# One hybrid layer on eight cores: order of the first convolution tile, attention's channels by tile, two filler products between the head sums

## The chip, the cores and the metric

The kernel runs on the 8 cores of one Trainium2 chip, as one program with its own data on each core. No core talks to another. The metric is the device time of the slowest core, in microseconds; lower is better. In the text PE is TensorE, DVE is VectorE, ACT is ScalarE, POOL is GpSimd and SP is SyncE. "Span" is the time from a core's first to its last instruction.

## The reference, cut to what matters

```python
x = x + mamba(layernorm(x))       # x: (4, 512, 128); 8 heads, state 64, 4 conv taps, 256 inner channels
x = x + experts(layernorm(x))     # 8 experts, 2 chosen for each token
x = x + attention(layernorm(x))   # sequence and batch swap roles: 16 heads of 8, over the 4 rows of the batch
x = x + experts(layernorm(x))

# the beginning of mamba, where the change's first half lies
h = rms(hidden) * g_in
proj = h @ W_in.T                              # z, x, B, C, dt
x = silu(conv4(x) + conv_b)                    # depthwise, 4 taps, causal
# attention, where its second half lies
q, k, v = x @ in_proj.T + bias                 # each 128 channels
attn = softmax(<q/|q|, k/|k|> * exp(min(logit_scale, cap)))
o = (attn @ v * head_scale) @ out_w.T + out_b
```

## The kernel before, in words

A core owns 64 positions of each of the 4 sequences (256 tokens, two tiles of 128, `NOWN = 2`) and computes the mamba states of everything ahead of them for itself, so its 16 token tiles (`NT`) hold a whole window. Everything stays in SBUF; after the loads at the start there is no transfer until the two stores of the result.

Each engine has one block of code, and the order in it is written out by hand: nothing is scheduled by a program. Engines meet at semaphores (`wait_ge` and `then_inc`). A float32 product that must be exact is made of three products of rounded halves: leading by leading, leading by trailing, trailing by leading (`product`, L1130). HI and LO are the two halves of an operand; a leading half is a rounding copy by ACT, a trailing half is a subtraction by DVE.

The beginning. PE spreads the four taps over the partitions, two products into `convA` and `convB` (L1219 to 1222). DVE multiplies W_x by them, half of the taps at a time, into `wtap` (L787 to 792). ACT rounds each half (`rounded_taps`, L516) and DVE makes the trailing half (`trailing_taps`, L802). Meanwhile ACT and DVE normalize the token tiles, PE transposes them (`turn`, L1141, into `turnA` and `turnB`), ACT rounds the result (L525 and `rounded`, L527), and DVE makes its trailing half (`trailing_halves`, L796, and `trailing`, L751). The convolution of a token tile is 12 products of 256 columns, 4 taps by 3 (`conv_tile`, L1170). Ahead of the first stand 4 filler products (`keep_busy`, L1241) and three waits (`stateEven<-ident` in the trace). PE then makes the tiles in pairs (`PAIRS`), with small products for the step sizes between the taps (`step_size`, L1155).

What else hangs on the beginning: ACT's copy `hown` (L538) waits for DVE's second `trailing_halves`; behind it on ACT stand six copies (L543), a rounding of W_B, four copies of constants and the softplus of the own tiles' step sizes (L568); DVE makes the rates `laR` of it (L828 to 831); POOL multiplies them into `A2` (L417 to 423, four products, `A` in the trace); and PE needs the last of them for its second product at L1262, which is written ahead of the pairs 3 to 7 of the convolution.

Attention. `turn_rows` (L1394) transposes the two normalized tiles with filler products ahead of each; ACT copies them to `aT`, 128 columns each (L695); POOL doubles them into `aT2` (L482) when both are there. PE has four filler products, waits for both tiles, and makes k and q, each one product of 256 columns (`channels`, L1493), then two of the four blocks of v (`values`, L1502). ACT squares and copies k (L697, L699) and squares q; DVE copies q and multiplies q by k (`prod`, L1078). PE sums the squares by head (L1514, L1518; semaphore `head_psum` 1), makes the other two blocks of v, and sums `prod` by head, 8 instructions for each of two tiles (L1527; `head_psum` 2), with 3 and 4 filler products ahead of them. Behind `head_psum` 1 DVE and ACT make the reciprocal lengths (L1084 to 1097, ends with `rqk`); the softmax begins at L1099 (`sc`) when `rqk` and `head_psum` 2 are there.

Experts (L1400, called twice): `share(q)` (L1433) spreads the experts' weights over the partitions, DVE's `gate_shares(q)` (L1001) waits for it, `down(q)` (L1441) makes the output.

## Time and profile before

| what | value |
|---|---|
| time, median of 3 runs | 118.44 us (117.9 to 118.87) |
| the profiled execution's own time | 116.24 us |
| its span on the slowest core (core 5) | 114.5 us |
| spans of cores 0 to 7 | 113.5, 113.5, 113.3, 113.5, 112.9, 114.5, 114.1, 112.3 us |
| mean granted clock of TensorE | 1.000 on seven cores, 0.999 on core 7 |
| PE, share of the span | 92%, weight loads 84% |
| DVE, ACT, POOL | 63%, 48%, 30% |

The profile is of one execution, taken on all cores; its page is that of core 5. Times in it count from the core's first instruction. The profiled execution is 1.74 us longer than the span, and 2.2 us below the median of the runs. Ends of matmuls are modelled, so PE's idle time is read best where the next weight load (PEld) starts. An fp32 product is printed as two instructions.

### The profile page before, as it was taken

What the parts mean: (1) busy time and instruction counts of PE and PEld (TensorE: products, weight loads), DVE (VectorE), ACT (ScalarE), POOL (GpSimd) and SP (SyncE); (2) the same over time, 40 slices, a digit from 0 to 9 for tenths busy, and PEclk for the clock granted to TensorE, in tenths of its full rate; (3) what the DMA queues carried; (4) which work ended last, traced back from release to release, by engine and by line L of the source; (5) the groups of instructions that cost most, each with busy time, mean ns of one, the idle gap of its engine ahead of it and who ended that gap; (6) DMA issues with size and microseconds to landing.
All of it is one profiled execution on the core that took longest, in us unless ns stands there. A gap on an engine that the chain in (4) does not pass through costs nothing.

```text
span 114.5 us, 2361 instructions; the slowest of 8 cores (112.3 to 114.5 us)
## 1 busy us (share of the span) xinstructions
PE 105.8 (92%) x892; PEld 96.6 (84%) x892; DVE 72.0 (63%) x220; ACT 55.1 (48%) x127; POOL 34.4 (30%) x68
## 2 busy tenths in 40 slices
PE   0949999999999999999999899999999969999991
PEld 0319899999999998999888698899989968888991
DVE  0369599679381954904655964698626684666962
ACT  0309469952458952027325353998025011159900
POOL 6983145599508050003300150014140000300320
PEclk9999999999999999999999999999999999999999
DMA  2859996000000000000000000000000000000001
GB/s 60 92 110 315 315 287 230 0 0 3 3 0 6 0 0 0 6 0 0 0 6 0 0 0 6 0 0 0 3 0 6 0 0 0 0 0 6 0 0 46
DMA packets 2255, 4.29 MB, mean 37 GB/s; under 512 B 538, under 2 KB 1218, under 8 KB 2116
## 3 DMA queue, kind: packets, MB, share of 16 engines
q1 hardware_dynamic: 1936, 4.04, 12.8%
q8 instruction: 7, 0.11, 0.4%
q10 hardware_dynamic: 308, 0.10, 0.4%
q14 instruction: 4, 0.03, 0.1%
HBM read 4.01 MB, written 0.13 MB: 36 GB/s over the span
## 4 chain that ended last, share of the span: by engine, by line
PE 82%; DVE 7%; DMA 6%; issue 1%; ACT 1%; ACTq 0%; DVEq 0%
PE convA L1133 10%; PE stateEven L1214 10%; PE convB L1133 9%; DMA cols<-in_cols 6%; PE convC L1133 5%; PE stateEven L1206 4%; PE stateOdd L1445 3%; PE small L1445 3%; PE turnA L1133 3%; PE turnB L1133 2%; PE stateOdd L1206 2%; PE convC L1344 2%; PE stateOdd L1133 2%; PE small L1165 2%; PE convB L1527 1%; PE small L1128 1%
## 5 line engine op out<-in xcount | busy, mean ns | idle before, releaser
L356 POOL TENSOR_TENSOR lr<-lv,minus_half 128x1 f32<-128x1 f32 (+1 forms) x10 | 7.6, 756 | 20.6 <-DVE lv L948 16.6
L1133 PE MATMUL convA<-WxT,hT 128*128 128x256 f32 x84 | 12.6, 292 | 0.0
L1214 PE MATMUL stateEven<-WxT 128*128 128x256 f32 x70 | 11.2, 297 | 0.0
L1133 PEld LDWEIGHTS convA<-WxT,hT 128*128 128x128 f32 x84 | 10.9, 189 | 0.2
L1214 PEld LDWEIGHTS stateEven<-WxT 128*128 128x128 f32 x70 | 9.3, 193 | 0.2
L474 POOL TENSOR_SCALAR xc<-xc 128x512 f32<-128x512 f32 x4 | 3.3, 815 | 18.4 <-ACT xc L668 18.4
L731 DVE BATCH_NORM_STATS2 bst<-x 128x6 f32<-128x128 f32 x16 | 3.5, 281 | 5.6 <-DMA x<-in_x 5.6
L593 ACT ACTIVATE xc<-xc 128x512 f32<-128x512 f32 x7 | 4.2, 626 | 5.5 <-DVE xc L781 5.5
L868 DVE TENSOR_TENSOR xs<-xc,dec 128x512 f32<-128x512 f32 x6 | 4.0, 689 | 4.1 <-ACT xc L593 4.1
L1019 DVE TENSOR_TENSOR xc<-xc,xs 128x512 f32<-128x512 f32 (+1 forms) x10 | 5.7, 584 | 0.3
L1133 PE MATMUL convB<-WxT,hT 128*128 128x256 f32 x36 | 5.4, 293 | 0.0
L1206 PE MATMUL stateEven<-xs,h 128*128 128x256 f32 (+1 forms) x16 | 5.0, 404 | 0.0
L1445 PE MATMUL stateOdd<-wdn,xc 128*128 128x128 f32 x32 | 5.0, 278 | 0.0
L419 POOL TENSOR_TENSOR A<-laR,tri 128x512 fp32r<-128x512 f32 x4 | 4.5, 1160 | 1.2 <-DVE laR L831 1.2
L1445 PE MATMUL small<-wdn,xc 128*128 128x128 f32 x32 | 4.9, 275 | 0.0
L1206 PE MATMUL stateOdd<-xs,h 128*128 128x256 f32 (+1 forms) x16 | 4.7, 385 | 0.0
L1221 PE MATMUL convA<-xs,ones_r 1*128 1x512 f32 x2 | 2.1, 1136 | 2.7 <-POOL headmean L351 2.7
L1133 PEld LDWEIGHTS convB<-WxT,hT 128*128 128x128 f32 x36 | 4.6, 189 | 0.0
L1214 PE MATMUL stateEven<-ident 128*128 128x128 f32 x22 | 4.5, 379 | 0.0
L454 POOL TENSOR_TENSOR e<-sz,dec 128x512 f32<-128x512 f32 x1 | 1.1, 1137 | 10.7 <-ACT sz L648 10.7
L1445 PEld LDWEIGHTS stateOdd<-wdn,xc 128*128 128x128 f32 x32 | 4.2, 192 | 0.0
L1445 PEld LDWEIGHTS small<-wdn,xc 128*128 128x128 f32 x32 | 4.2, 192 | 0.0
(326 smaller groups left out, 293.7 us busy)
## 6 DMA issues: line engine op xcount, KB each, us to landing
x<-in_x SPq DMA_DIRECT2D x4, 256.0 KB, 7.3
gu_raw<-in_gu SPq DMA_DIRECT2D x1, 1024.0 KB, 12.0
wzbc<-in_wzbc SPq DMA_DIRECT2D x1, 640.0 KB, 9.9
wdn<-in_dn SPq DMA_DIRECT2D x1, 512.0 KB, 12.3
attw<-in_att SPq DMA_DIRECT2D x1, 256.0 KB, 10.4
wx<-in_wx SPq DMA_DIRECT2D x1, 128.0 KB, 6.7
conv_bias<-in_bias SPq DMA_DIRECT2D x1, 128.0 KB, 7.9
WoT<-in_wo SPq DMA_DIRECT2D x1, 128.0 KB, 11.8
```

Of the source, the lines that this page charges most:

```text
L356: pool.tensor_tensor(dst, src, minus_half[:, 0:n], ALU.pow).then_inc(done[1], 1)
L419: pool.tensor_tensor(A2[:, a, g, :, :, :], parity(laR[:, a, :].bitcast(F32), g).unsqueeze(3).to_broadcast([P, NOWN, NPAIR, CH]), tri[:, :] ...
L474: pool.tensor_scalar(up[:, e, :], up[:, e, :], GLU_LIMIT + 1.0, 1.0 - GLU_LIMIT, ALU.min, ALU.max).then_inc(clip_ready, 1)
L593: act.activation(x_pair, x_pair, ACT.Silu).then_inc(xc_ready, 1)
L731: ins = dve.bn_stats(bst[:, i, :], x[:, i, :])
L868: dve.tensor_tensor(by_head(xs[:, a:z + 1, :]), by_head(xc[:, a:z + 1, :]), per_head(dec[:, a * H:(z + 1) * H], 2), ALU.mult).then_inc(xs_ ...
L1019: dve.tensor_tensor(av[:, e, c], up[:, e, c], gl[:, e, c], ALU.mult).then_inc(av_ready, 1)
L1133: ins = pe.matmul(dst, left(a), right(b), start=start and n == 0, stop=stop and n == 2, skip_group_check=shared_bank)
L1165: ins = pe.matmul(pS[:, P + 2 * H * i:P + 2 * H * (i + 1)], tokens(a, i, PAD), Wc[:, :, :].rearrange("p a h -> p (a h)"), start=a == HI, s ...
L1206: ins = pe.matmul(sum_bank(b), h[at:at + k, i, :], xs[at:at + k, i, :], start=n == 0, stop=i >= NT - NB, skip_group_check=True)
L1214: pe.matmul(where[:, 0:rows.shape[1]], weights, rows, start=True, stop=True)
L1445: ins = pe.matmul([pZ[1], pS][t][:, 0:DM], av[:, e, t * P:(t + 1) * P], wdn[:, e, :], start=False, stop=e == E - 1)
```

## The change

First, the beginning. The second half of the taps (taps 2 and 3) is made ahead of the first on PE and DVE; ACT rounds it at the old place and the other half (taps 0 and 1) only after `rounded(1)`; the trailing halves follow in the same new order. The four filler products ahead of the first convolution tile go, and that tile is made by `first_tile`: the same 12 products in another order, with a wait ahead of each group for just what it reads. Second, attention. The channels of k and q are made by tile of 128 tokens, and the products of the first tile no longer wait for the second; ACT and DVE wait for both tiles' products. The four filler products ahead go, the last two blocks of v move from ahead of the first sum of `prod` to behind it, the three filler products ahead of that sum go, and of the four between the sums two stay. Third, in both expert layers `share(3)` stands ahead of `down(0)` and its wait instead of behind.

```diff
--- before.py
+++ after.py
@@ -514,11 +514,10 @@
 
             scaled(0, 0)
             def rounded_taps(half):
-                act.wait_ge(wtap_made, half + 1)
+                act.wait_ge(wtap_made, 2 - half)
                 k = slice(half * TAPS // 2, (half + 1) * TAPS // 2)
                 copy(WxT[:, HI, k, :], wtap[:, k, :], wtap_hi)
 
-            rounded_taps(0)
             rounded_taps(1)
             act.wait_ge(hT_psum, 1)
             act.wait_ge(col_in, 16)
@@ -530,6 +529,7 @@
                 copy(hT[:, HI, :, at:at + P], pT[g % 2][:, :].rearrange("p (b l) -> p b l", b=NB), hT_hi, col("gin"))
 
             rounded(1)
+            rounded_taps(0)
             act.wait_ge(wc_psum, 1)
             act.activation(Wc[:, HI, :], pS[:, H:2 * H], ACT.Copy)
             copy(bm[:, :], pS[:, 2 * H:3 * H], wc_hi)
@@ -693,7 +693,7 @@
             for t in range(NOWN):
                 act.wait_ge(xnT_psum, NOWN + t + 1)
                 copy(aT[:, t * P:(t + 1) * P], xnT_bank[t], aT_ready)
-            act.wait_ge(k_psum, 1)
+            act.wait_ge(k_psum, NOWN)
             act.activation(ksq[:, :, :, :], pT[1][:, 0:TOK].rearrange("p (m l) -> p m l", m=NB).unsqueeze(2).to_broadcast(
                 [P, NB, 2, CH]), ACT.Square).then_inc(sq_ready, 1)
             copy(kc[:, :], pT[1][:, 0:TOK], k_ready)
@@ -784,9 +784,9 @@
             stats(0)
             stats(1)
             dve.wait_ge(wx_in, 16)
-            for half in range(2):
+            for half in (1, 0):
                 k = slice(half * TAPS // 2, (half + 1) * TAPS // 2)
-                dve.wait_ge(taps_psum, half + 1)
+                dve.wait_ge(taps_psum, 2 - half)
                 dve.tensor_tensor(wtap[:, k, :], wx[:, :].unsqueeze(1).to_broadcast([P, TAPS // 2, DI]),
                                   pX[half][:, :].rearrange("p (t c) -> p t c", t=TAPS // 2),
                                   ALU.mult).then_inc(wtap_made, 1)
@@ -800,15 +800,15 @@
                                          ALU.mult, ALU.subtract).then_inc(h0_lo, 1)
 
             def trailing_taps(half):
-                dve.wait_ge(wtap_hi, half + 1)
+                dve.wait_ge(wtap_hi, 2 - half)
                 k = slice(half * TAPS // 2, (half + 1) * TAPS // 2)
                 dve.tensor_tensor(WxT[:, LO, k, :], wtap[:, k, :], WxT[:, HI, k, :].bitcast(F32),
                                   ALU.subtract).then_inc(wtap_lo, 1)
 
-            trailing_taps(0)
+            trailing_taps(1)
             trailing_halves(0)
             trailing(1, slice(0, 2), first_rows)
-            trailing_taps(1)
+            trailing_taps(0)
             trailing_halves(1)
             dve.wait_ge(wc_hi, 1)
             dve.tensor_tensor(Wc[:, LO, :], pS[:, H:2 * H], Wc[:, HI, :].bitcast(F32), ALU.subtract).then_inc(wc_made, 1)
@@ -1070,7 +1070,7 @@
             experts(0)
             normal_rows(1)
 
-            dve.wait_ge(q_psum, 1)
+            dve.wait_ge(q_psum, NOWN)
             dve.tensor_copy(qc[:, :], pT[0][:, 0:TOK]).then_inc(prod_ready, 1)
             dve.wait_ge(prod_ready, 1)
             dve.wait_ge(k_ready, 1)
@@ -1172,8 +1172,6 @@
                 i = PAIRS[n][c]
                 dst = conv_bank(n)[:, c * DI:(c + 1) * DI] if n < LAST else last_bank[c][:, 0:DI]
                 for tap in range(TAPS):
-                    if n == 0 and c == 0 and tap % (TAPS // 2) == 0:
-                        pe.wait_ge(wtap_lo, tap // (TAPS // 2) + 1)
                     ins = product(dst, lambda a: tokens(a, i, tap), lambda a: WxT[:, a, tap, :], start=tap == 0,
                                   stop=n != LAST and tap == TAPS - 1)
                     if group is not None and tap < TAPS - 1:
@@ -1214,9 +1212,36 @@
                     pe.matmul(where[:, 0:rows.shape[1]], weights, rows, start=True, stop=True)
 
 
+            def first_tile():
+
+                i, dst = PAIRS[0][0], conv_bank(0)[:, 0:DI]
+
+                def part(tap, a, b):
+                    pe.matmul(dst, tokens(a, i, tap), WxT[:, b, tap, :], start=tap == PAD and a == b,
+                              stop=tap == 0 and a == LO)
+
+                pe.wait_ge(wtap_made, 2)
+                pe.wait_ge(hT_hi, 1)
+                pe.wait_ge(wtap_lo, 1)
+                part(3, HI, HI)
+                part(3, HI, LO)
+                pe.wait_ge(halo_ready, 1)
+                part(2, HI, HI)
+                part(2, HI, LO)
+                pe.wait_ge(first_rows, 1)
+                part(3, LO, HI)
+                part(2, LO, HI)
+                pe.wait_ge(wtap_hi, 2)
+                part(1, HI, HI)
+                part(0, HI, HI)
+                pe.wait_ge(wtap_lo, 2)
+                for tap in (1, 0):
+                    part(tap, HI, LO)
+                    part(tap, LO, HI)
+
             pe.wait_ge(const_made, 1)
             pe.wait_ge(taps_in, 16)
-            for half in range(2):
+            for half in (1, 0):
                 c = slice(half * TAPS * DI // 2, (half + 1) * TAPS * DI // 2)
                 pe.matmul(pX[half][:, :], ones_r[0:1, :].bitcast(F32), taps_row[:, c], start=True,
                           stop=True).then_inc(taps_psum, 1)
@@ -1238,11 +1263,7 @@
                 ins = pe.matmul(pS[:, 2 * H + k * n:2 * H + (k + 1) * n], cols[:, at:at + 1].to_broadcast([P, P]),
                                 headmean[:, :], start=True, stop=True)
             ins.then_inc(wc_psum, 1)
-            keep_busy(4, ident[:, :], ident[:, :])
-            pe.wait_ge(wtap_made, 2)
-            pe.wait_ge(first_rows, 1)
-            pe.wait_ge(halo_ready, 1)
-            conv_tile(0, 0)
+            first_tile()
             conv_tile(0, 1, group=0)
             pe.wait_ge(hT_ready, 1)
             conv_tile(1, 0)
@@ -1468,9 +1489,9 @@
                 pe.wait_ge(gub_made, 3)
                 for t in range(NOWN):
                     pe.matmul([pZ[1], pS][t][:, 0:DM], wT[:, t * P:(t + 1) * P], down_bias[:, :], start=True, stop=False)
+                share(3)
                 pe.wait_ge(dn_in, 16)
                 down(0)
-                share(3)
                 for q in range(1, NQ):
                     down(q)
 
@@ -1482,20 +1503,23 @@
             pe.wait_ge(av_ready, NQ + 1)
             for dst, name in ((pT[0], "q"), (pT[1], "k")):
                 pe.matmul(dst[:, 0:TOK], brow[:, BIAS[name][0]:BIAS[name][1]],
-                          ones_r[:, :].unsqueeze(1).to_broadcast([CH, NOWN, P]), start=True, stop=False)
+                          ones_r[:, :].unsqueeze(1).to_broadcast([CH, NOWN, P]), start=True, stop=False,
+                          skip_group_check=True)
             for t in range(NB):
                 bias_rows(pX[0][:, t * DM:(t + 1) * DM], "v", start=t == 0, stop=False)
             turn_rows(1, (8, 5))
-            keep_busy(4, WxT[:, HI, 0, 0:P], WxT[:, HI, 0, :])
-            pe.wait_ge(aT_ready, NOWN)
             pe.wait_ge(att_in, 16)
 
-            def channels(dst, n, done):
-
-                pe.matmul(dst[:, 0:TOK], attw[:, n * DM:(n + 1) * DM], aT[:, :], start=False, stop=True).then_inc(done, 1)
-
-            channels(pT[1], 1, k_psum)
-            channels(pT[0], 0, q_psum)
+            def channels(dst, n, t, done):
+
+                c = slice(t * P, (t + 1) * P)
+                pe.matmul(dst[:, c], attw[:, n * DM:(n + 1) * DM], aT[:, c], start=False, stop=True,
+                          skip_group_check=True).then_inc(done, 1)
+
+            for t in range(NOWN):
+                pe.wait_ge(aT_ready, t + 1)
+                channels(pT[1], 1, t, k_psum)
+                channels(pT[0], 0, t, q_psum)
             pe.wait_ge(aT2_ready, 1)
             pe.wait_ge(vw_made, 2)
 
@@ -1518,9 +1542,10 @@
                 ins = pe.matmul(n2_bank[:, t * AH:(t + 1) * AH], qsq[:, t * P:(t + 1) * P], heads[:, :], start=True,
                                 stop=True)
             ins.then_inc(head_psum, 1)
-            values((2, 3))
             for t in range(NOWN):
-                keep_busy((3, 4)[t], WxT[:, HI, 0, 0:P], WxT[:, HI, 0, :])
+                if t:
+                    values((2, 3))
+                    keep_busy(2, WxT[:, HI, 0, 0:P], WxT[:, HI, 0, :])
                 pe.wait_ge(prod_ready, t + 2)
                 for m in range(NB):
                     at = (t * NB + m) * AH
```

## Rows read from the trace of the kernel before

**Rows 1.** The page: its first line and the clock line of the 40 slices
```profile
span 114.5 us, 2361 instructions; the slowest of 8 cores (112.3 to 114.5 us)
...
PEclk9999999999999999999999999999999999999999
```

**Rows 2.** The chain of waits, core 5, 14 to 28 us: start, us, what
```profile
14.41 1.00 PE stateEven L1214 x8
15.41 1.79 PE convA L1133 x15
...
27.97 0.47 PE turnB L1262 x2
```

**Rows 3.** Timeline, core 5, 10 to 16 us: start, us, engine, line, operation [idle before]
```profile
10.81 0.61 ACT L495 ACTIVATE WxT<-xs 128x512 fp32r<-128x512 f32 x1
...
13.35 0.69 ACT L495 ACTIVATE hT<-turnB,cols 128x512 fp32r<-128x512 f32 x1 [0.17 <-PE turnB L1128]
...
14.07 0.48 DVE L754 SCALAR_TENSOR_TENSOR hT<-turnB,cols,hT 128x256 fp32r<-128x256 f32 x1 [0.37 <-ACT hT L495]
...
14.43 0.29 POOL L400 TENSOR_SCALAR_AFFINE_SELECT upto_half<-ones 128x128 f32<-128x128 f32 x1
...
14.47 0.79 DVE L805 TENSOR_TENSOR WxT<-xs,WxT 128x512 fp32r<-128x512 f32 x1
...
15.70 0.47 ACT L495 ACTIVATE hown<-turnA,cols 128x256 f32<-128x256 f32 x1 [1.00 <-DVE wgu L799]
```

**Rows 4.** Timeline, core 5, 22 to 28 us
```profile
22.92 4.52 POOL L419 TENSOR_TENSOR A<-laR,tri 128x512 fp32r<-128x512 f32 x4 [1.25 <-DVE laR L831]
...
24.06 0.75 DVE L754 SCALAR_TENSOR_TENSOR hT<-turnA,cols,hT 128x512 fp32r<-128x512 f32 x1 [0.62 <-ACT hT L495]
...
27.57 0.42 PEld L1262 LDWEIGHTS turnB<-A,after_half_r 128*128 128x128 f32 x2
```

**Rows 5.** Timeline, core 0, 14 to 28 us
```profile
14.93 0.47 ACT L495 ACTIVATE hown<-turnA,cols 128x256 f32<-128x256 f32 x1 [1.28 <-DVE wgu L799]
...
22.14 4.52 POOL L419 TENSOR_TENSOR A<-laR,tri 128x512 fp32r<-128x512 f32 x4 [1.03 <-DVE laR L831]
...
26.78 0.30 PEld L1262 LDWEIGHTS turnB<-A,after_half_r 128*128 128x128 f32 x2 [0.31 <-issue]
...
26.81 0.71 PE L1262 MATMUL turnB<-A,after_half_r 128*128 128x512 f32 x2
```

**Rows 6.** The chain of waits, core 5, attention, 84 to 91 us
```profile
84.49 0.47 PE stateEven L1214 x4
84.96 0.59 PE turnB L1495 x2
...
85.98 0.44 PE convA L1505 x4
...
88.36 0.35 PE stateEven L1214 x3
...
89.51 0.57 PE stateEven L1214 x4
...
90.98 0.30 DVE sc L1099
```

**Rows 7.** Timeline, core 5, attention: POOL, ACT and DVE
```profile
84.87 0.61 POOL L482 COPY aT<-aT 128x512 f32<-128x512 f32 x1 [1.15 <-ACT aT L495]
...
85.59 0.60 ACT L697 ACTIVATE ksq<-turnB 128x512 f32<-128x512 f32 x1 [0.79 <-PE turnB L1495]
...
87.85 0.26 DVE L1084 TENSOR_SCALAR n2c<-convC 128x96 f32<-128x96 f32 x1
...
89.88 0.29 DVE L1096 TENSOR_TENSOR rqk<-rn,rq 128x128 f32<-128x128 f32 x1
```

**Rows 8.** Timeline, core 5, first expert layer
```profile
78.94 0.69 DVE L1007 SCALAR_TENSOR_TENSOR xs<-xs,stateEven 128x512 f32<-128x512 f32 x1 [0.29 <-PE stateEven L1437]
```

**Rows 9.** The waits of PE, core 5: us in total, times, longest
```profile
PE convB L1539 <- DVE gu_raw L1116: 0.9, 1, 0.9
```

## The prediction

> **What bounds the kernel now.** I read the cores first, then the page, then the chain of waits from its end backwards, then the timeline around each place that the diff touches, on the slowest core and on others.
>
> The page says that the slowest of the cores spans 114.5 us and that TensorE's granted clock is at its upper level (2.4 GHz) in all forty slices [rows 1]. The chain of waits is PE for most of its length, so an edit pays if PE's order of work gets shorter and no other engine's result is late afterwards. At the beginning the chain runs through the filler products and straight into the first convolution tile [rows 2]. That looks like 1.00 us of pure gain.
>
> The timeline tells more. In the first 16 us ACT and DVE work by turns on what PE has turned [rows 3], and the first tile is followed, some 12 us later, by a product that needs POOL's four `A2` products. On core 5 these start at 22.92 and take 4.52, so they end at 27.44, and the weight load that waits for them starts at 27.57 [rows 4]. On core 0 they run from 22.14 to 26.66, the load starts at 26.78, and PE's weight loads stood idle for 0.31 ahead of it [rows 5]. So the load comes 0.12 to 0.13 after POOL on both, and on core 0 PE is waiting there already. Where does POOL's start come from? From ACT's copy `hown`: it starts at 15.70 on core 5 and at 14.93 on core 0, and POOL starts 7.22 and 7.21 later [rows 3 to 5]. Two cores with different arrivals and the same distance: between the two lies an unbroken queue of ACT, DVE and POOL, and PE has no part in it. This chain, not PE, sets the time at 28 us.
>
> In attention the chain is PE's again, from the second turned tile to the last head sum, with fillers in three places [rows 6]. The softmax begins at 90.98; what else it needs, `rqk`, is done at 89.88 + 0.29 = 90.17 [rows 6, 7]. So PE is late by 0.8 there, and PE's fillers do cost time.
>
> **The beginning, part by part.** PE: four fillers go, 1.00 [rows 2]. The 12 products of the tile are the same, at 1.79/15 = 0.119 each [rows 2]. They may start at 14.41, where the fillers began; the leading half of the second group of token tiles is ready at 13.35 + 0.69 = 14.04, its trailing half at 14.07 + 0.48 = 14.55, when four of the products are under way [rows 2, 3]. Eight products reach to 14.41 + 8 x 0.119 = 15.36, about when the last trailing taps are there, and the other four to 15.84, where the tile ended at 15.41 + 12 x 0.119 = 16.84. So PE itself is 1.0 us ahead.
>
> ACT and DVE: rounding taps 0 and 1 now follows `rounded(1)`. ACT is done with that at 14.04, a rounding takes 0.61, DVE follows within 0.03 (14.04 to 14.07) [rows 3]; so the last `trailing_taps` starts between 14.56 (if the two copies overlap by a tenth, an estimate) and 14.68, and it started at 14.47. It is 0.09 to 0.21 later, I take 0.12. Behind it in DVE's queue is `trailing_halves(1)`, behind that `hown` on ACT, behind that the chain that ends in `A2`. The same 0.12 goes through it: `A2` ends at 27.56 on core 5. The move of the taps' order on PE and in DVE's first multiplications issues the same instructions and is worth nothing; no DMA moves.
>
> So PE comes 1.0 us earlier to L1262 and waits there. On the way it is late once more, for the trailing half that DVE made at 24.06 to 24.81 [rows 4]; that wait is inside the later one and adds nothing. What is left: on core 0 the product ends with POOL plus 26.81 + 0.71 - 26.66 = 0.86 [rows 5]. On core 5 that would have been 28.30, and it ended at 27.97 + 0.47 = 28.44 [rows 2]: 0.14 of slack, the only part of the 1.00 that can be had, and only on that core. With the delay of 0.12: core 5 gains 0.02, core 0 loses 0.12. I take +0.05 for the half, with bounds from -0.14 (no delay, core 5) to +0.21 (full delay, a core like 0). The cover of the lost 1.0 us is POOL's chain; if it were not there, all of it would come out.
>
> Weighed against a rule: DVE's trailing taps took 0.79 at 14.47, while a POOL operation that reads SBUF ran from 14.43 to 14.72 [rows 3], so DVE did not stand still for all of it. The Trainium skill, page "SBUF — State Buffer", section "SBUF: two separate sides", says that DVE with two SBUF inputs and a GpSimd operation that reads SBUF take one port pair by turns, the second fully blocked. By that rule the pass begins at 14.72 in both kernels, the delay is 0 on core 5 and the half is worth -0.14; by the row it is worth -0.02.
>
> **Attention, part by part.** The second turn ends where the fillers begin, at 84.49. Four fillers go, 0.47. Until now k took 0.59 and q 0.43 (84.96 to 85.98) as four passes of 256 columns; now they are eight passes of 128, at 0.44/4 = 0.11 each, 0.88 [rows 6]. PE is through at 85.37. But the blocks of v need POOL's `aT2`, which is ready at 84.87 + 0.61 = 85.48 as before [rows 7]; this is what is late next. A product behind a fresh wait showed 0.59 - 0.44 = 0.15 more [rows 6]. So v begins at 85.63 instead of 85.98: 0.35 of the 0.47 + 0.14 stays. ACT's squares of k, 0.60 long [rows 7], start at 84.49 + 6 x 0.11 + 0.15 + 0.04 = 85.34, end at 85.94 and are needed at 86.07, so they fit; its order and DVE's copies all move with them. The added waits (`k_psum` and `q_psum` for both tiles) have behind them on ACT and DVE only work that needs both.
>
> Behind that the first sums come 0.35 earlier. Then three fillers go, 0.35, and two of four, half of 0.57, 0.28 [rows 6]; the moved v blocks cost the same at either place and are read only by the last products of the softmax. Together 0.35 + 0.35 + 0.28 = 0.98. The other input of the softmax moves by 0.35 only, since its work starts with the first sums (`n2c` at 87.85 [rows 7]): to 89.82, where PE now ends at 90.00. That is 0.18 of slack, so PE still ends last and the gain is capped at 1.16. Each product that now meets a semaphore alone may cost 0.15, of which there are up to two more than counted: 0.98 - 0.30 = 0.68 at the low end. I take 0.90, bounds 0.6 and 1.15. From there on the rest of the kernel moves as a block.
>
> **The experts.** DVE waited 0.29 for `share(3)` ahead of its pass at 78.94 [rows 8]. That wait goes, but PE runs on through the same instructions in another order, and the `down` products found their input ready. Worth 0, unless the saved 0.29 lets something end sooner, which on this chain nothing does.
>
> **The sum.** -0.90 + 0.05 = -0.85. The profiled execution's 116.24 becomes 115.4; the runs' median lies 2.2 above it for reasons outside the span, and 118.44 becomes 117.6, 0.7% less.
>
> **Rivals.**
> Both halves pay. If `A2` did not bind, for instance because ACT or DVE get through earlier in the new order, the first half would be worth its whole 1.00: 118.44 - 0.90 - 1.00 = 116.5. For it speaks that the waits of PE on core 5 show nothing at L1262; against it the idle time on core 0 and the equal 7.2 us [rows 5].
> Attention pays half. If the waits by tile and for `aT2` cost a restart each, three or four times 0.15 come off, and the late `hown` takes 0.12: -0.9 + 0.5 + 0.1 = -0.3, 118.1. For it: four fresh waits in 1 us of work. Against it: in the trace loads run ahead of the products.
> The clock falls (the other side). Nine fillers go and PE now stands still at 24 and 27 us. If its clock fell to the lower level (1.2 GHz) there, each us of it costs 0.5 us of PE's work. From 1.7 us at half rate on, the gain of 0.85 is gone; with 4 us it is 118.44 - 0.85 + 2.0 = 119.6. Against it: PE waits 0.9 us at L1539 and the clock is at the upper level in every slice [rows 1, 9], and the new gaps (0.2 and 0.6) are shorter. The Trainium skill, page "TensorE: Matmul & The Clock Gate", section "HAM oscillation — how this bites in real kernels", warns of this, that gaps between bursts bring the half rate back; this trace has gaps and no such fall.
>
> **How the numbers follow.** Forecast 0.66, its own range 117.1 to 118.1 (-1.29 to -0.39, the bounds added). Both halves pay 0.13, attention pays half 0.16, the clock 0.05. One per cent is 1.18 us, about what a measurement of this kernel can tell from no change. Faster by more: both halves (0.13) and the low tail of the forecast (0.09), 0.22. Slower by more: the clock, 0.04. Within it: 0.74. The range reaches into both neighbours: 116.8 to 118.5.
>
> **What would show it.** In the new profile: the first tile starts some 1 us earlier; the last `trailing_taps` and `hown` about 0.1 later against the turn; POOL starts 7.2 after `hown`; PE idle for 0.5 or more ahead of the second product at L1262, whose load comes 0.12 after POOL; from there to the attention nothing changed. In attention v starts with `aT2`, `n2c` 0.35 and `sc` 0.9 earlier against the second turn, with `rqk` done just ahead. `gate_shares(3)` without its wait and the time of `down` unchanged. I am wrong if `A2` follows PE's lead, if `sc` follows `rqk` and not PE, or if the clock line has a digit below 9.

## The result and the profile after

The changed kernel is slower. Its median is 118.5 us of 22 runs (117.06 to 121.5) beside 118.36 of 22 runs of the kernel before on the same chip (116.07 to 129.58). Runs of both kernels were disturbed, and those of before by more, so the two medians lie close; over the undisturbed runs the ratio is 1.0145, with a 95% interval from 1.0113 to 1.0176: a loss of 1.5%, small but clear of the noise. I had forecast 117.6, a gain of 0.7%. The profiled execution took 117.45 us (before 116.24).

The page of the changed kernel, its first line and the clock line, answers to [rows 1]:

```profile
span 115.7 us, 2334 instructions; the slowest of 8 cores (112.4 to 115.7 us)
...
PEclk9999999999999999999999999999998559999999
```

Three digits of the clock line are below 9: 30 slices of 115.7/40 = 2.89 us lie ahead of them, so they cover 86.8 to 95.5 us, the middle of attention. The spans and mean granted clocks of some cores, 0 the slowest:

```profile
core 0: 115.7 us, clock 0.971
...
core 4: 112.4 us, clock 0.985
...
core 6: 113.9 us, clock 1.000
core 7: 114.1 us, clock 0.985
```

Cores 1, 2, 3 and 5 are at 0.970 too. Seven of eight cores lost the upper clock for a part of the execution; core 6 did not, and so it shows what the change does apart from the clock.

**The beginning.** The chain of waits of core 0 (start, us, what) answers to [rows 2]:

```profile
13.60 0.69 ACT hT L495
14.29 0.53 ACT WxT L495
...
14.85 0.69 DVE WxT L805
15.54 0.41 DVE wgu L799
...
15.97 0.48 ACT hown L495
16.44 3.05 ACT wgu L543 x6
...
23.18 4.53 POOL A L419 x4
...
27.85 0.70 PE turnB L1283 x2
```

Before, this chain ran through PE. Now it runs through the first rounding, the taps, `hown`, ACT's long series and POOL's `A2`, and reaches PE only at 27.85, with the second product. The timeline of core 0 (the columns of [rows 3 to 5]):

```profile
14.40 1.93 PE L1220 MATMUL convA<-WxT,hT 128*128 128x256 f32 x12
...
15.59 0.53 PEld L1220 LDWEIGHTS convA<-WxT,hT 128*128 128x128 f32 x4 [0.20 <-DVE WxT L805]
...
16.41 0.30 PEld L1165 LDWEIGHTS small<-Wc,wgu 128*128 128x128 f32 x2
...
23.18 4.52 POOL L419 TENSOR_TENSOR A<-laR,tri 128x512 fp32r<-128x512 f32 x4 [1.24 <-DVE laR L831]
...
27.82 0.30 PEld L1283 LDWEIGHTS turnB<-A,after_half_r 128*128 128x128 f32 x2 [0.67 <-issue]
```

How far ahead is PE? A mark that both kernels have behind the first tile is the load of the first `step_size` product (L1165). In the kernel before, on core 5:

```profile
16.92 0.31 PEld L1165 LDWEIGHTS small<-Wc,wgu 128*128 128x128 f32 x2
```

From the rounding of `hT` (13.60) to that load pass 16.41 - 13.60 = 2.81; before it was 16.92 - 13.35 = 3.57 [rows 3]. PE is 0.76 ahead of core 5 of before. Over all eight cores the medians are 2.81 and 3.23, which makes 0.42. From the same rounding to `hown` pass 15.97 - 13.60 = 2.37, before 15.70 - 13.35 = 2.35 on core 5 [rows 3]; over all eight cores the medians are 2.37 and 2.23. POOL's `A2` starts 23.18 - 15.97 = 7.21 behind `hown`, ends at 27.70, and the load comes at 27.82, 0.12 later, after 0.67 of idling. All that PE won is spent there.

**Attention, on the core that kept its clock.** Two rows of the kernel before, core 5: the turn that attention begins with, and the first product with the softmax's result.

```profile
84.16 0.33 PE L1128 MATMUL convB<-ident,xn 128*128 128x128 f32 x1
...
94.09 1.13 PE L1539 MATMUL convB<-ident,gu_raw 128*128 128x128 f32 x8 [0.87 <-DVE gu_raw L1116]
```

The same place in the changed kernel, core 6, PE and DVE:

```profile
84.25 0.33 PE L1128 MATMUL convB<-ident,xn 128*128 128x128 f32 x1
...
87.73 0.26 DVE L1084 TENSOR_SCALAR n2c<-convC 128x96 f32<-128x96 f32 x1
...
89.21 0.96 PE L1552 MATMUL convB<-heads,gu_raw 128*128 128x16 f32 x8
...
89.76 0.29 DVE L1096 TENSOR_TENSOR rqk<-rn,rq 128x128 f32<-128x128 f32 x1
...
90.28 0.29 DVE L1099 TENSOR_TENSOR sc<-convB,rqk 128x128 f32<-128x128 f32 x1 [0.23 <-PE convB L1552]
...
90.46 2.06 PE L1212 MATMUL stateEven<-WxT 128*128 128x256 f32 x15
...
93.37 1.13 PE L1564 MATMUL convB<-ident,gu_raw 128*128 128x128 f32 x8 [0.84 <-DVE gu_raw L1116]
```

Distances from the turn: `n2c` 87.73 - 84.25 = 3.48, before 87.85 - 84.16 = 3.69; `sc` 6.03, before 90.98 - 84.16 = 6.82 [rows 6, 7]; the first of the last products 9.12, before 9.93. So attention gained 0.81 here. `sc` starts 0.23 behind `rqk`'s end (90.05), and its releaser is PE's last sum, as forecast. The first step of that gain is in the chain of core 0, whose clock was still whole there:

```profile
84.39 0.20 PE convB L1128
...
85.67 0.68 PE convA L1529 x4
```

The turn ends at 84.39 + 0.20 = 84.59 and v begins 1.08 later, before 85.98 - 84.49 = 1.49 [rows 6].

**Attention, on a core that did not.** Core 0, the same operations:

```profile
84.26 0.33 PE L1128 MATMUL convB<-ident,xn 128*128 128x128 f32 x1
...
87.55 1.04 PE L1552 MATMUL convB<-heads,gu_raw 128*128 128x16 f32 x8
...
89.49 1.72 PE L1552 MATMUL convB<-heads,gu_raw 128*128 128x16 f32 x8
...
91.76 3.57 PE L1212 MATMUL stateEven<-WxT 128*128 128x256 f32 x15
95.12 1.33 PE L1564 MATMUL convB<-ident,gu_raw 128*128 128x128 f32 x8
```

The first eight sums of dots take 1.04 on both cores. The second eight take 1.72 instead of 0.96, the 15 fillers behind them 3.57 instead of 2.06, and since the fillers stand ahead of the products, these begin 95.12 - 84.26 = 10.86 behind the turn: 1.74 later than on core 6 and 0.93 later than before. The view by windows shows the clock (columns: stretch, then busy us and count of PE, PE's loads, DVE, ACT and POOL, the granted clock, the DMA share, GB/s). Core 0:

```profile
84.00:88.00 4.00, 4.00 (x33) 3.63 (x32) 2.17 (x5) 1.57 (x5) 0.61 (x1) 1.00 0.00 0
88.00:92.00 4.00, 4.00 (x23) 3.84 (x23) 1.90 (x7) 0.57 (x2) 0.00 (x0) 0.61 0.01 4
92.00:96.00 4.00, 4.00 (x21) 4.00 (x22) 2.74 (x9) 0.31 (x1) 0.00 (x0) 0.54 0.00 0
96.00:100.00 4.00, 3.86 (x31) 3.35 (x29) 2.01 (x9) 0.56 (x2) 0.90 (x2) 1.00 0.00 0
```

and core 6:

```profile
88.00:92.00 4.00, 4.00 (x34) 3.90 (x34) 2.54 (x9) 0.88 (x3) 0.00 (x0) 1.00 0.00 0
```

A granted clock of 0.61 over 4 us is 0.39 x 4 / 0.5 = 3.1 us at the lower level (1.2 GHz) and 0.9 at the upper (2.4); 0.54 makes 3.7 us. So core 0 ran at half rate for 6.8 us, from 88.9 to 95.7, and was back at the upper level for the expert layer. Read finely, cores 1, 2, 3 and 5 show the same length, cores 4 and 7 about half of it, core 6 nothing. PE was busy for all of the 4 us in which the clock fell and of the 4 us ahead of it: no gap announced it. What PE did ahead of the fall on core 0 were k, q, four products of v, and then 20 head sums of 16 columns in one row (12 into `convC`, 8 into `convB`, 86.2 to 88.6). In the kernel before, 12 sums are followed by four products of v and three fillers, then come 8 sums, four fillers and the last 8.

**How often.** Each run lists its cores. Of 176 core-runs of the changed kernel 137 have a mean clock below 0.99 (90 at 0.97, 40 at 0.985, 7 at 0.956); in every one of the 22 runs at least one core has. Their median spans are 115.5 at 0.97, 112.9 at 0.985 and 113.2 at 1.00. The time is that of the slowest core, so one at 0.97 is enough.

**The experts.** DVE's pass at L1007 that waited 0.29 [rows 8] starts at once: its row has no idle time ahead (core 0, DVE):

```profile
78.67 0.68 DVE L1007 SCALAR_TENSOR_TENSOR xs<-xs,stateEven 128x512 f32<-128x512 f32 x1
```

### The profile page after: what moved, and what is told of

The parts are those of the page before. It is cut to its first block, busy times and chain, and to the rows that moved or that the text cites. A ratio compares the mean times of both kernels' runs of the same rounds, so it can differ in the third digit from the quotient of the medians.

```text
span 115.7 us, 2334 instructions; the slowest of 8 cores (112.4 to 115.7 us)
## 1 busy us (share of the span) xinstructions
PE 107.6 (93%) x879; PEld 97.7 (84%) x879; DVE 71.7 (62%) x220; ACT 54.9 (47%) x127; POOL 34.4 (30%) x68
## 4 chain that ended last, share of the span: by engine, by line
PE 69%; DVE 8%; ACT 8%; DMA 5%; POOL 5%; issue 2%; DVEq 0%; ACTq 0%; POOLq 0%
PE stateEven L1212 9%; PE convA L1133 8%; PE convB L1133 6%; DMA x<-in_x 5%; POOL A L419 4%; PE stateEven L1204 4%; PE small L1466 3%; PE stateOdd L1466 3%; ACT wgu L543 3%; PE turnA L1133 3%; PE convC L1133 2%; PE turnB L1133 2%; PE stateOdd L1204 2%; PE convB L1552 2%; PE convC L1365 2%; PE stateOdd L1133 2%
## 5 line engine op out<-in xcount | busy, mean ns | idle before, releaser
L1133 PE MATMUL convA<-WxT,hT 128*128 128x256 f32 x72 | 11.0, 293 | 0.0
L1133 PEld LDWEIGHTS convA<-WxT,hT 128*128 128x128 f32 x72 | 9.5, 189 | 0.2
L1246 PE MATMUL convB<-xs,ones_r 1*128 1x512 f32 x2 | 2.0, 1122 | 3.2 <-DMA xs<-in_taps 3.2
L454 POOL TENSOR_TENSOR e<-sz,dec 128x512 f32<-128x512 f32 x1 | 1.1, 1138 | 10.7 <-ACT sz L648 10.7
L356 POOL TENSOR_TENSOR yrs<-yv,minus_half 128x1 f32<-128x1 f32 x2 | 1.1, 562 | 9.8 <-DVE yv L932 9.8
```

What stands on the lines that cost most here:

```text
L356: pool.tensor_tensor(dst, src, minus_half[:, 0:n], ALU.pow).then_inc(done[1], 1)
L1133: ins = pe.matmul(dst, left(a), right(b), start=start and n == 0, stop=stop and n == 2, skip_group_check=shared_bank)
```

## The experiments

All twelve were run against the kernel before on the same chip, in three sets; a ratio below 1 is faster than before. The theory: nine fillers less let TensorE's clock fall in attention. The rivals: the time is lost at the beginning, by the load that waits for `A2`, or in attention's new waits, with the clock only a companion. "Low core-runs" are those with a mean clock below 0.99.

### The halves apart

`beginning_alone` is the changed kernel with attention's block, its two waits and `share(3)` as before:

```diff
-            act.wait_ge(k_psum, NOWN)
+            act.wait_ge(k_psum, 1)
-            dve.wait_ge(q_psum, NOWN)
+            dve.wait_ge(q_psum, 1)
-                share(3)
                 pe.wait_ge(dn_in, 16)
                 down(0)
+                share(3)
...
             turn_rows(1, (8, 5))
+            keep_busy(4, WxT[:, HI, 0, 0:P], WxT[:, HI, 0, :])
+            pe.wait_ge(aT_ready, NOWN)
... (and the rest of attention's block as before)
```

> Only the beginning is changed; attention and experts are as before. Theory (the clock fell in attention because fillers went there, and the beginning is hidden behind POOL's A2): granted clock 1.00 on nearly all cores as in the kernel before, hown about 0.1 us later against the turn, time within 0.3% of before (118.4 to 118.8). Rival (the beginning's shift or its new idle time is what lowers the clock later): mean clock 0.97 on several cores as in the changed kernel, time 1% or more above before.

Measured: 116.83 beside 116.85, ratio 1.0019 [0.9978, 1.0059], no low core-run of 80. From the rounding of `hT` to the end pass 101.00 (median of the cores), in the kernel before 100.88. The half is worth +0.1, which was forecast as +0.05, and it doesn't touch the clock. The loss is not here.

`attention_alone` is the kernel before with these parts of the change:

```diff
-            act.wait_ge(k_psum, 1)
+            act.wait_ge(k_psum, NOWN)
...
-            dve.wait_ge(q_psum, 1)
+            dve.wait_ge(q_psum, NOWN)
...
-            keep_busy(4, WxT[:, HI, 0, 0:P], WxT[:, HI, 0, :])
-            pe.wait_ge(aT_ready, NOWN)
+            for t in range(NOWN):
+                pe.wait_ge(aT_ready, t + 1)
+                channels(pT[1], 1, t, k_psum)
+                channels(pT[0], 0, t, q_psum)
...
-            values((2, 3))
             for t in range(NOWN):
-                keep_busy((3, 4)[t], WxT[:, HI, 0, 0:P], WxT[:, HI, 0, :])
+                if t:
+                    values((2, 3))
+                    keep_busy(2, WxT[:, HI, 0, 0:P], WxT[:, HI, 0, :])
```

> Only attention is changed (channels by tile, nine fillers fewer, two v blocks moved); beginning and experts as before. Theory (clock in attention): stretches of granted clock 0.50 between 88 and 96 us on most cores, mean clock 0.97 to 0.985 there, time 1% to 1.7% above before, the same as the whole change within 0.3%. Rival (the beginning or the late hown does it): clock 1.00, time 0.7% below before, as the prediction had it.

Measured: 118.36, ratio 1.018 [1.0041, 1.0319], 21 of 32 core-runs low; the kernel before, same set, 0 of 104. So the fall is in this half, and with it a loss; how large it is, this wide interval doesn't settle. Window of its core 4:

```profile
88.00:92.00 4.00, 4.00 (x18) 3.85 (x18) 1.99 (x8) 0.00 (x0) 0.00 (x0) 0.50 0.00 0
```

From 88 to 92 PE is busy throughout at 0.50. Cores that kept the clock took 9.12 from turn to product, the three at 0.97 10.7 to 11.2, the two at 0.985 9.15 and 9.23. In the changed kernel the cores at 0.97 took 10.0 to 11.2. Not all of the time of this execution comes from the fall: its slowest core, 2 with 115.8 us, kept its clock and was late ahead of attention, for a reason told at `tile_only`.

### The fillers back

`nine_fillers_back` is the changed kernel with its nine missing fillers in their three places:

```diff
             turn_rows(1, (8, 5))
+            keep_busy(4, WxT[:, HI, 0, 0:P], WxT[:, HI, 0, :])
             pe.wait_ge(att_in, 16)
...
             for t in range(NOWN):
+                if not t:
+                    keep_busy(3, WxT[:, HI, 0, 0:P], WxT[:, HI, 0, :])
                 if t:
                     values((2, 3))
-                    keep_busy(2, WxT[:, HI, 0, 0:P], WxT[:, HI, 0, :])
+                    keep_busy(4, WxT[:, HI, 0, 0:P], WxT[:, HI, 0, :])
```

> The whole change, but the nine filler products of attention are put back (four ahead of the channels, three ahead of the first sums of prod, two more between the sums); the per-tile channels and the moved v blocks stay. Theory (fewer fillers lower the clock): granted clock 1.00 on nearly all cores, time within 0.4% of before. Rival (the new order of the products, not the fillers, lowers the clock): clock 0.97 on most cores and the time stays 1% or more above before.

Measured: low core-runs fall from 137 of 176 to 4 of 32, so the fillers hold the clock. But not wholly: the profile caught two cores with a fall,

```profile
core 6: 115.9 us, clock 0.971
core 7: 118.2 us, clock 0.957
```

and one such core sets the time. Four runs, 116.36 to 119.89 with a median of 118.96, gave no ratio; the time is inconclusive. On the cores that kept the clock the distance from turn to product is 10.00, before 9.93: the tile by tile order has gained nothing by itself when its fillers are back. The two blocks of v are still at their new place in this kernel.

`four_back` has only the first `+` line (four fillers ahead of k and q), `three_back` only the pair behind `for t` (three ahead of the first sums of `prod`):

> The whole change, with only the four filler products ahead of the channels put back (0.47 us of PE, 0.14 of it beside the wait for aT2). Theory of the clock: as for three back, between the whole change and nine back, with some more effect; time 0.2% to 1.2% above before. Rival (the fillers ahead of the channels lie too early to count): 78% of the cores fall as in the whole change.

> The whole change, with only the three filler products ahead of the first sums of prod put back (0.35 us of PE). Theory of the clock: six fillers fewer instead of nine, so fewer cores fall than in the whole change (there 78% of them), but still more than with all nine back (4 of 32); time between, 0.3% to 1.3% above before. Rival (this group alone holds the clock): as with nine back.

Measured: four back 118.12, ratio 1.0151 [1.0096, 1.0206], 25 of 32 low; three back 117.95, ratio 1.0078 [0.9998, 1.0158], 20 of 40 low. The share of low core-runs is 0.78 with four back, as in the changed kernel (137/176), and 0.50 with the three between the sums. Neither group is enough alone. That the place behind the first sums matters more than the one ahead of k and q is likely from these shares, but not shown: they come from four and five runs, and `attention_alone`, with none of the nine back and the beginning as before, had 0.66.

`tile_only` takes the other side, the kernel before with k and q per tile, and all nine fillers and v where they were:

```diff
-            act.wait_ge(k_psum, 1)
+            act.wait_ge(k_psum, NOWN)
...
-            dve.wait_ge(q_psum, 1)
+            dve.wait_ge(q_psum, NOWN)
...
             keep_busy(4, WxT[:, HI, 0, 0:P], WxT[:, HI, 0, :])
-            pe.wait_ge(aT_ready, NOWN)
-            channels(pT[1], 1, k_psum)
-            channels(pT[0], 0, q_psum)
+            for t in range(NOWN):
+                pe.wait_ge(aT_ready, t + 1)
+                channels(pT[1], 1, t, k_psum)
+                channels(pT[0], 0, t, q_psum)
```

> The kernel before with the channels made by tile and nothing else: all fillers (4, 3 and 4) and the v blocks where they were, the beginning and the experts as before. Theory: the clock stays at 1.00 on nearly every core, and the time is within 0.3% of before, since the fillers ahead of the channels still fill the time that tiles save. Rival (the products by tile lower the clock by themselves, which would explain the 4 of 32 with nine fillers back): some cores at 0.97, 0.5% or more above before.

Measured: 1 low core-run of 32, and turn to product 10.00. Four runs with a median of 118.71 (116.69 to 119.99) gave no ratio. What it does say: the passes by tile don't bring the fall.

The mean span of all its cores, 114.6, is above before's 114.0 without a low mean clock to blame, and the path gives only 0.07 of it. One source of such scatter stands in its trace. From `hown` to attention's turn pass 70.22 on core 5 and 68.2 to 68.3 on the other seven. On core 5, PE's loads of the eight filler instructions ahead of the first tile, and of the tile:

```profile
13.16 1.83 PEld L1214 LDWEIGHTS stateEven<-ident 128*128 128x128 f32 x8
14.87 2.52 PEld L1133 LDWEIGHTS convA<-WxT,hT 128*128 128x128 f32 x15
```

The same loads take 0.97 and 1.83 on core 4. At first PE works at half rate on other cores too (in the kernel before 9 such loads take 1.99 from 8.25 on core 5), and this one stayed there some 2 us longer, while the view of the granted clock prints 1.00 in both stretches. So the mean clock doesn't show it. Cores 0 to 2 of `attention_alone` (70.14 to 70.21 from `hown` to the turn) and core 2 of `share_alone` (70.14) have the same; nothing of the change is in that place there. Whether the untraced runs of `tile_only` had it isn't shown.

### The gap behind the sums

Could the 0.84 us that PE waits ahead of L1564 be at fault? `gap_filled` fills it:

```diff
-            keep_busy(15, WxT[:, HI, 0, 0:P], WxT[:, HI, 0, :])
+            keep_busy(23, WxT[:, HI, 0, 0:P], WxT[:, HI, 0, :])
```

> The whole change, with 23 instead of 15 filler products behind the attention's bias rows, so that PE's wait of 0.84 us ahead of the product at L1564 is filled too. Theory: the clock falls at 88 to 90 us, ahead of these fillers, so they can't prevent the fall; at the lower level each costs twice the time and stands ahead of L1564, so 8 more cost 8 x 0.24 = 1.9 us less the old wait: 0.5% to 1.5% above the changed kernel. Rival (it is the later idle stretch at 92 to 93 us that lowers the clock): clock back to 1.00 and time 0.5% below before.

Measured: 118.67, ratio 1.0219 [1.0147, 1.029], 29 of 32 low. It is no cure, since the clock falls ahead of that place; and where it has fallen the eight more are run at half rate on the path. PE on core 3:

```profile
91.36 5.00 PE L1212 MATMUL stateEven<-WxT 128*128 128x256 f32 x23
```

### Other work in the sums, in place of fillers

The head sums send 16 columns each, and take 0.96/8 = 0.12 all the same. `wide_sums` sends the 16 columns of `heads` eight times, 128 columns, into the same PSUM banks, in an order in which each result is written last in its place; the sums come out as before:

```diff
-        n2_bank = pX[2][:, 0:(NOWN + NB) * AH]
+        n2_bank = pX[2][:, P:P + (NOWN + NB) * AH]
...
-            for m in range(NB):
-                pe.matmul(n2_bank[:, (NOWN + m) * AH:(NOWN + m + 1) * AH], ksq[:, m, :, :].rearrange("p a l -> p (a l)"),
-                          heads[:, :], start=True, stop=True)
+            wide_heads = heads[:, :].unsqueeze(1).to_broadcast([P, P // AH, AH])
+            for m in reversed(range(NB)):
+                at = P + (NOWN + m + 1) * AH
+                pe.matmul(pX[2][:, at - P:at], ksq[:, m, :, :].rearrange("p a l -> p (a l)"),
+                          wide_heads, start=True, stop=True)
... (the two sums of q's squares in the same way)
-                    ins = pe.matmul(dot_bank[:, at:at + AH], prod[:, t, m, :], heads[:, :], start=True, stop=True)
+                    ins = pe.matmul(pX[1][:, at:at + P], prod[:, t, m, :], wide_heads, start=True, stop=True)
```

> The whole change with no filler put back, but each of the 28 head-sum instructions (squares and prod) moves 128 columns instead of 16: the same 16 head sums eight times over, in windows of which the next instruction overwrites what isn't wanted. A pass of 128 columns took 0.11 us in the channels and one of 16 took 0.117 in the sums, so the order of work takes no longer. Theory (the clock falls because, with the fillers gone, the array does too little between 84 and 90 us, as the sums stream few columns): far fewer cores at a mean clock of 0.97, and a time below that of the kernel before by 0.3% to 0.8%, the attention gain as it was forecast. Rival (what matters is the count of instructions or the gaps between them): clock 0.97 on most cores as in the whole change, 1% or more above before.

Measured: 116.24 beside 116.67, ratio 0.9952 [0.9887, 1.0018], and 0 low core-runs of 32 with not one filler added. The interval still reaches past 1; the gain in time is measured further down. Window of its core 0:

```profile
87.00:91.00 4.00, 4.00 (x35) 3.81 (x34) 2.76 (x10) 0.59 (x3) 0.00 (x0) 1.00 0.01 4
```

Its timeline, the turn, the first eight sums of dots and the products:

```profile
83.81 0.33 PE L1128 MATMUL convB<-ident,xn 128*128 128x128 f32 x1
...
87.18 1.06 PE L1555 MATMUL convB<-heads,gu_raw 128*128 128x128 f32 x8
...
93.00 1.13 PE L1567 MATMUL convB<-ident,gu_raw 128*128 128x128 f32 x8 [0.83 <-DVE gu_raw L1116]
```

Eight sums of 128 columns take 1.06, those of 16 took 1.04. Turn to product is 93.00 - 83.81 = 9.19 (9.19 to 9.22 on its eight cores), 0.07 more than on the core of the changed kernel that kept its clock. Same waits, same order, same missing fillers, another content of the sums, and the clock stays: this is the run that tells the clock from attention's new waits.

Three more for the size, in a third set with 11 runs each. (There cores 6 and 7 show 0.988 to 0.993 in the kernel before too, for a reason told at the end; only 0.97 and less is counted as low in this set.) `wide_attention` is the kernel before with attention's half and wide sums, `wide_only` the kernel before with wide sums alone:

> The kernel before with the change's attention and the wide head sums; the beginning and the experts are as before. Theory (attention is worth 0.8 to 0.9 us with the clock held, the beginning costs 0.1): clock 1.00 on nearly every core, time 0.7% below the kernel before, and at or just below wide_sums. Rival (the beginning gives something after all): 0.2% or more above wide_sums.

> The kernel before with wide head sums and nothing else. Theory (wide sums cost PE nothing, and here the clock is at its upper level anyway): time within 0.2% of before. Rival (the wide sums are faster or slower by themselves, and the gain of wide_sums is theirs and not that of the kept clock): 0.3% or more away from before.

Measured: 116.84 beside 117.35, ratio 0.9931 [0.989, 0.9972]; and 117.15, ratio 1.001 [0.9966, 1.0055]. Neither has a low core-run in 88. In the times wide sums by themselves cost and bring nothing that can be measured; in the trace of `wide_only` turn to product is 10.01 to 10.02, 0.09 more than before. With them the attention half is worth 0.7% of 117.35, 0.81 us by the times (0.33 to 1.29 by the interval) and 9.93 - 9.22 = 0.71 by the traces. Without the 0.09 of the wide sums that is 0.80, what core 6 showed.

`wide_late_diff` goes on from `wide_sums` and puts the product that waits for `A2` behind work that is ready:

```diff
+            pe.wait_ge(xb_ready, 1)
+            conv_tile(3, 0, group=3)
             pe.wait_ge(const_r, 1)
...
                 ins.then_inc(diff_psum, 1)
-            pe.wait_ge(xb_ready, 1)
-            conv_tile(3, 0, group=3)
+            conv_tile(3, 1)
...
             project(wB, wB_made, BT_psum, M_exp)
-            conv_tile(3, 1)
```

> The whole change with wide head sums (128 columns), and besides PE's two products that need POOL's A2 are moved behind the first tile of pair 3 of the convolution, with that pair's second tile behind them and the projection of B after it. Theory (the beginning's 1.0 us is there on PE and is spent waiting for A2): the wait of 0.67 us ahead of the second of them goes, PE stays ahead, and the time falls by 0.4 to 0.8 us below wide_sums, 0.8% to 1.2% below the kernel before. Rival (there is a second wait just behind, for instance ACT's exponentials or the rates of the later tokens): the wait only moves to the projection of B or to the sums, and the time equals wide_sums within 0.2%.

Measured: 116.63 beside 117.35, ratio 0.9936 [0.9887, 0.9984], no more than `wide_attention` has. Two lines of its core 0, PE's loads:

```profile
27.60 0.42 PEld L1285 LDWEIGHTS turnB<-A,after_half_r 128*128 128x128 f32 x2
...
31.61 0.30 PEld L1311 LDWEIGHTS small<-rest,ones 128*128 128x128 f32 x2 [0.18 <-DVE rest L860]
```

The wait for `A2` is gone, but at 31.61 PE waits for `rest`, at the end of a queue on ACT and DVE. In ACT's order the exponentials that read the product (L579) stand ahead of the softplus that makes `dt` (L556), in every one of the kernels; here the product comes later, they run from 28.02, and the softplus starts at 29.51 though its input is there at 28.01. From `hown` to attention's turn pass 68.13 instead of 68.28 (medians of its cores 0 and 2 to 5, and of all cores of the kernel before), so 0.15 of the 0.67 came through. The wait moved on.

### The experts' order

```diff
+                share(3)
                 pe.wait_ge(dn_in, 16)
                 down(0)
-                share(3)
```

> The kernel before with share(3) ahead of down(0) in both expert layers and nothing else. Theory: DVE's wait of 0.29 ahead of gate_shares(3) goes, PE's order has the same length; time within 0.2% of before, clock 1.00. Rival (it frees something on the path): 0.2% to 0.5% faster.

Measured: 117.19, ratio 0.9989 [0.9944, 1.0034]. Nothing, as forecast. The profile caught one core, 7, with the fall in attention, 0.959; the kernel before, in the same set, has two such core-runs of 264.

## Why the prediction was wrong

**What failed.** "The clock falls" stood among the rivals with a chance of 0.05. It happened in every run, on at least one core. Its mechanism was stated as idling ("Nine fillers go and PE now stands still at 24 and 27 us"), and that was the step that failed: the wrong place and the wrong sign to look for. In the sum the fillers' removal stood as pure gain, and its cost in clock was put at nothing. PE did idle 0.67 at 27 us on all cores, the new gap was real, and the clock stayed at 1.00 there; it fell some 60 us later in a stretch in which PE was never idle. My evidence against the rival, that PE waits 0.9 us at L1539 without losing its clock [rows 9] and that the new gaps are shorter, was true and beside the point: it says what gaps do, not what the fillers do. I had taken the fillers of attention for idle time filled. Taken out from among the 28 head sums (12 of squares, 16 of dots), with two blocks of v moved away from between them, they leave PE as busy by the profile as it was, and its clock falls. `wide_sums` shows that with other sums in the same places the clock stays.

The Trainium skill, page "TensorE: Matmul & The Clock Gate", section "HAM oscillation — how this bites in real kernels", which I had weighed, puts the return of the half rate down to gaps between bursts. On core 0 the fall at 88.9 us has PE busy for 4.00 of 4.00 us on either side, so the trace does not agree here, and the measurement decides.

**The size of the rival.** I had priced it at 0.5 us for each us at half rate. On core 0 6.8 us at half rate cost 1.74 at the products against core 6, 0.26 for each, because DVE's softmax runs beside the fillers (core 6 has 0.84 of slack at L1564, core 0 none). The core-runs at 0.985, with about half the stretch, have 112.9 as their median span, no more than those at 1.00 (113.2): up to that length the slack takes nearly all, and on cores 4 and 7 of the profile the products began 9.3 to 9.4 behind the turn. Against the forecast gain of 0.85 the long stretch leaves a loss of 0.9 at the products, and from the rounding of `hT` to the end the median core took 102.10 (before 100.88), 1.2 more. That is the difference of the profiled executions, 117.45 and 116.24. The ratio of the runs makes some 1.7 us; the other 0.5 isn't accounted for.

**The base of the sum.** The prediction put the 2.2 us between the profiled execution and the runs' median down to reasons outside the span. That reading was wrong. In every run that lists its cores the time is 1.7 to 1.8 above the span of its slowest core, so the rest of the spread lies in the spans; one cause that a trace shows is the late start at full rate told at `tile_only`.

**The beginning.** Forecast +0.05; measured +0.1 (`beginning_alone`, ratio 1.0019). `A2` binds on all eight cores, with the load 0.12 behind POOL. `hown` is 0.14 later in the medians (0.12 forecast), and POOL follows 7.2 behind it on six cores. On cores 4 and 5 it is 7.64 and 8.31: there ACT waited 0.32 and 1.00 for the transfer of `wzbc`, so the queue that the prediction called unbroken has a transfer that can join it. PE's own lead, forecast as 1.00, was mis-sized: it is 0.76 against core 5 of before and 0.42 in the medians. The four products at the end of the tile waited 0.20 for the trailing taps, of which I had said that they would be there. And 1.00 was read on core 5, where the fillers began 0.90 behind the start of the rounding; on core 0 of before they began 0.49 behind it (13.19 - 12.70), so part of them stood over a wait. The rival in which both halves pay is refuted.

The rule of the Trainium skill that I had weighed ("SBUF — State Buffer", section "SBUF: two separate sides") would have the trailing taps wait for POOL. In the changed kernel on core 0 they run from 14.85 to 15.54, 0.69 long, with a POOL operation from 14.69 to 14.98 across their start, and 0.69 is its unhindered time (0.68 on six cores of the kernel before): they were not held. In the kernel before they were held for 0.1 on core 5 (0.79) and 0.07 on core 6, which is why `hown` is only 0.02 later than on core 5 of before, but 0.14 in the medians. And in the changed kernel POOL was held by them. Its core 5:

```profile
13.61 0.70 DVE L805 TENSOR_TENSOR WxT<-xs,WxT 128x512 fp32r<-128x512 f32 x1
...
13.72 0.74 POOL L400 TENSOR_SCALAR_AFFINE_SELECT upto_half<-ones 128x128 f32<-128x128 f32 x1
```

The POOL operation takes 0.29 in [rows 3], where it begins ahead of DVE's pass; begun inside DVE's pass it takes 0.74 and ends 0.15 behind the pass. Five of the eight cores show the same, with 0.74 to 0.78. So the trace agrees with the rule as far as one of the two is blocked while the other works, and in the changed kernel that was POOL; a wait of DVE until the printed end of POOL's operation, 14.72 in my working, did not come (DVE would have ended at 15.41 then, and ended at 15.26).

**Attention.** Forecast 0.90 out of 0.98; measured 0.81 on the core with its clock, and 0.81 by the times of `wide_attention`. The term that was mis-sized is the first, v's start. By the chains v begins 1.08 behind the turn's end instead of 1.49, 0.41 sooner. But behind the wait for `aT2` its four products hold the chain for 0.68 instead of 0.44 [rows 6], and `n2c` came 0.21 sooner, not 0.35. At `sc` the gain is 6.82 - 6.03 = 0.79, so the two groups of fillers gave 0.58 of their 0.63. `sc` follows PE and not `rqk`, as forecast. "Attention pays half", 0.16, is refuted for the mechanism too.

**The experts and the marks.** `share(3)` is worth 0, as forecast, with DVE's wait gone. Of the three marks that I had named for being wrong, `A2` following PE and `sc` following `rqk` did not come; a clock digit below 9 did.

**Open.** Why seven cores lose the clock and one doesn't in the same execution, and why four of 32 core-runs still lose it with all nine fillers back, isn't settled. In that last kernel the two blocks of v are the part of attention that is not as before or as in `tile_only`, and no run puts them back alone, so their move may have a share in the fall. What the clock follows isn't shown either: the runs show that fillers or wider sums in these places hold it. The kernel before itself shows two falls in 264 core-runs of the third set, so it stands close to the same edge. The times of `nine_fillers_back` and `tile_only` rest on four runs each without a ratio.

## What to carry to other kernels

A filler product between small products is not only cover for an idle stretch: taking it out can cost TensorE its clock although the profile shows PE busy throughout. Before fillers go, look at what is left around them, and afterwards at the mean clock of every core in every run (and at the rate of the first products, which it doesn't show), since on eight cores the time is that of the one that lost it. Where a small product takes nearly the same time with more columns, as here, the wider one can do the filler's work for little (0.09 us on the path, none measurable in the times); and an engine's lead is worth only what the next join lets through (0.76 won at the first tile, 0 behind `A2`).

## What was not expected of the hardware

- TensorE's granted clock fell to 0.50 with PE 4.00 of 4.00 us busy ahead of the fall (core 0), and came back after some 6.8 us, or half of that on cores 4 and 7; low mean clocks stand on 137 of 176 core-runs.
- A product of 16 columns and one of 128 take the same time in a row of eight: 1.04 and 1.06 us.
- In the third set, cores 6 and 7 showed a granted clock of 0.81, neither of the two levels, for 4.9 to 7.1 us between 39 and 48 us, in each of the four kernels traced; the kernel before has no trace in that set, but the same mean clock on these cores (0.99). Core 6 of `wide_late_diff`:

```profile
42.00:44.00 2.00, 2.00 (x22) 1.38 (x22) 0.78 (x2) 0.63 (x1) 0.00 (x0) 0.81 0.00 0
```

  The Trainium skill, page "TensorE: Matmul & The Clock Gate", section "Seeing it yourself", tells of a peak-current limiter that sets 13/16 of the clock, 0.81, for a whole die under dense matmuls. The level agrees; the extent does not, two of a die's four cores.
- Short DVE operations can stand for long beside POOL: in `wide_late_diff` one of 128x2 elements took 2.18 us, and ended at 27.24 with POOL's row of fills at L424 to L427 (from 25.72 to 27.21, the last line):

```profile
25.06 2.18 DVE L843 TENSOR_SCALAR res<-lro 128x2 f32<-128x2 f32 x1
...
27.01 0.20 POOL L427 MEMSET down_bias<- 128x128 f32 x1
```
